# A new stage order for a transformer block in one kernel: attention of the last chunks ahead of feed-forward products

### What does this kernel compute?

```python
mod = (silu(c) @ wmod).reshape(2, 6, 1, -1)
sa, ca, ga, sb, cb, gb = (mod[:, i] for i in range(6))
ga = (2 * (ga >= 0) - 1) * maximum(abs(ga), 0.25)      # gb alike
h = layernorm(x) * (1 + ca) + sa
q, k, v = split(conv3(h, conv_w) + conv_b, 3, axis=-1)  # 128 wide each
qh, kh, vh = (t @ w_t + b_t for t in (q, k, v))         # 16 heads of 64
p = softmax(causal(qh * 64 ** -0.5 @ kh.T))             # in blocks of 128 positions
x = x + ga * (((p @ vh) @ wo + bo) @ proj_w + proj_b)
h = layernorm(x) * (1 + cb) + sb
top2 = softmax(h @ router_w.T), two largest, normalised # combine: S x 16
delta = einsum('bse,bsr,eor->bso', combine, h @ A.T, B)
x = x + gb * (h @ base_w.T + base_b + 0.5 * delta)
```

### Which lines change?

The string `SCHEDULE` is written anew from its first to its last line; no other line of the kernel changes. Every stage stands in it once, as before. The convolution is listed in finer pieces (of 3 to 36 matmuls, in multiples of 3). From chunk 5 on, projections and attention of chunks 6 and 7 stand somewhat earlier against feed-forward products of chunks 5 and 6. The core of the diff is the first lines and the last third:

```diff
-        rp:0:0 ht:0:0 sil:0:0 na:0:0 na:1:0 halo:0:0 nb:0:0 nb:1:0 ht:0:1 row:0:0 cols:0:0 ht:1:0 ht:1:1 hs:0:0
-        hs:0:1 hs:1:0 hs:1:1 sp:0:0 sp:0:3 c:0:18 vb:0:0 sp:0:1 sp:0:4 sp:0:2 vb:0:1 halo:1:0 na:2:0 c:0:36 halo:2:0
-        c:0:18 row:0:2 nb:2:0 qk:0:4 qk:0:5 cols:0:2 c:0:18 sp:0:6 sp:0:5 c:0:18 qk:0:1 qk:0:3 pick:0:1 v:0:1 qk:0:0
-        qk:0:6 pick:0:0 qk:0:7 v:0:3 qk:0:2 m:0:0 hs:2:0 hs:2:1 s:0:0 ht:2:0 ht:2:1 e:0:0 lt:0:0 pj:0:0 row:0:3
-        pk:0:0 nz:0:0 na:3:0 v:0:0 m:0:1 s:0:1 ph:0:0 c:1:27 v:0:2 nb:3:0 na:4:0 c:1:9 nz:0:1 c:1:9 e:0:1 c:1:27
+        rp:0:0 sil:0:0 ht:0:0 na:0:0 na:1:0 nb:0:0 nb:1:0 row:0:0 cols:0:0 hs:0:0 hs:0:1 sp:0:0 ht:0:1 ht:1:0 hs:1:0
+        halo:0:0 ht:1:1 halo:1:0 hs:1:1 c:0:6 vb:0:0 sp:0:1 c:0:6 c:0:6 sp:0:2 sp:0:4 sp:0:5 vb:0:1 na:2:0 sp:0:3 c:0:21
+        c:0:12 c:0:6 c:0:9 c:0:3 c:0:3 halo:2:0 row:0:2 sp:0:6 qk:0:4 qk:0:5 lt:0:0 nb:2:0 c:0:18 cols:0:2 c:0:3 qk:0:1
+        c:0:15 qk:0:0 pick:0:0 pick:0:1 qk:0:6 v:0:1 m:0:0 qk:0:3 s:0:0 hs:2:0 hs:2:1 ht:2:0 ht:2:1 e:0:0 pj:0:0 row:0:3
+        nz:0:0 v:0:2 qk:0:2 na:3:0 qk:0:7 ph:0:0 m:0:1 s:0:1 nb:3:0 v:0:0 c:1:12 lt:0:1 na:4:0 c:1:27 nz:0:1 e:0:1
...
-        m:6:0 sp:0:15 gh:3:1 nz:5:3 qk:6:6 nz:6:0 ra:0:5 s:6:0 qk:6:2 e:6:0 pv:5:1 fl:3:0 ph:5:3 m:6:1 l2a:4:0
-        gbb:4:0 s:6:1 c:7:9 qk:6:3 pv:5:2 c:7:18 l2b:4:0 e:6:1 c:7:9 qk:6:7 sp:0:16 ph:6:0 fl:3:1 pv:5:3 m:6:2 s:6:2
-        hs2:4:0 qk:7:1 e:6:2 nz:6:1 v:6:2 v:6:0 wo:5:0 rb:3:0 c:7:9 ph:6:1 c:7:27 xr:5:0 lr:4:0 nz:6:2 xr:6:0 v:6:3
-        ro:4:0 s:6:3 pr:5:0 pr:5:1 m:6:3 rw:4:0 qk:7:4 l2a:5:0 ph:6:2 G:4:0 qk:7:5 qk:7:2 fb:4:1 e:6:3 pv:6:0 qk:7:0
-        fb:4:0 nz:6:3 G:4:1 v:6:1 qk:7:7 gh:4:0 m:7:0 pv:6:1 ph:6:3 l2b:5:0 nz:7:0 s:7:0 qk:7:6 e:7:0 hs2:5:0 qk:7:3
-        m:7:1 c:7:36 pv:6:2 s:7:1 gh:4:1 ph:7:0 fl:4:0 e:7:1 pv:6:3 lr:5:0 nz:7:1 ro:5:0 rw:5:0 wo:6:0 s:7:2 m:7:2
-        ph:7:1 G:5:0 pr:6:0 pr:6:1 e:7:2 nz:7:2 l2a:6:0 v:7:0 fl:4:1 s:7:3 gh:5:0 m:7:3 l2b:6:0 ph:7:2 e:7:3 G:5:1
-        hs2:6:0 fb:5:1 fb:5:0 nz:7:3 v:7:2 pv:7:0 gh:5:1 gbb:5:0 v:7:1 pv:7:1 ph:7:3 fl:5:0 v:7:3 lr:6:0 xr:7:0
-        ro:6:0 rw:6:0 G:6:0 pv:7:2 fl:5:1 G:6:1 pv:7:3 gh:6:0 gbb:6:0 wo:7:0 pr:7:0 pr:7:1 l2a:7:0 l2a:7:1 fb:6:0
-        l2b:7:0 l2b:7:1 hs2:7:0 fb:6:1 hs2:7:1 gh:6:1 fl:6:0 lr:7:0 ro:7:0 lr:7:1 fb:7:0 fb:7:1 ro:7:1 rw:7:0 rw:7:1
-        G:7:0 gbb:7:0 G:7:1 gh:7:0 gh:7:1 fl:6:1 fl:7:0 fl:7:1
+        qk:6:5 wo:4:0 G:3:1 xr:4:0 e:5:3 c:6:21 c:6:15 pv:5:0 pr:4:0 m:6:0 s:6:0 ph:5:2 gh:3:1 pv:5:1 nz:5:3 qk:6:2
+        pr:4:1 nz:6:0 sp:0:15 e:6:0 v:6:0 ra:0:5 ph:5:3 fl:3:0 m:6:1 qk:6:7 l2a:4:0 s:6:1 pv:5:2 qk:6:6 ph:6:0 gbb:4:0
+        fl:3:1 l2b:4:0 sp:0:16 c:7:3 c:7:15 e:6:1 pv:5:3 c:7:3 c:7:15 hs2:4:0 m:6:2 v:6:3 s:6:2 e:6:2 nz:6:1 rb:3:0
+        nz:6:2 ph:6:1 qk:7:1 c:7:6 xr:5:0 c:7:3 c:7:21 wo:5:0 v:6:2 c:7:6 s:6:3 lr:4:0 ro:4:0 m:6:3 rw:4:0 qk:7:5 e:6:3
+        pr:5:0 pr:5:1 fb:4:1 G:4:0 l2a:5:0 nz:6:3 ph:6:2 G:4:1 qk:7:0 pv:6:0 qk:7:4 v:6:1 fb:4:0 gh:4:0 qk:7:2 pv:6:1
+        m:7:0 l2b:5:0 ph:6:3 nz:7:0 s:7:0 qk:7:6 e:7:0 c:7:6 hs2:5:0 qk:7:7 c:7:30 m:7:1 pv:6:2 xr:6:0 gh:4:1 gbb:5:0
+        ph:7:0 s:7:1 fl:4:0 e:7:1 qk:7:3 nz:7:1 pv:6:3 lr:5:0 ro:5:0 v:7:2 s:7:2 wo:6:0 rw:5:0 m:7:2 v:7:0 pr:6:0 pr:6:1
+        ph:7:1 e:7:2 G:5:0 nz:7:2 l2a:6:0 gh:5:0 fl:4:1 s:7:3 m:7:3 ph:7:2 l2b:6:0 e:7:3 G:5:1 hs2:6:0 gbb:6:0 nz:7:3
+        pv:7:0 fb:5:1 fb:5:0 gh:5:1 fl:5:0 pv:7:1 v:7:1 ph:7:3 lr:6:0 ro:6:0 rw:6:0 v:7:3 G:6:0 pv:7:2 fl:5:1 xr:7:0
+        pv:7:3 G:6:1 gh:6:0 wo:7:0 pr:7:0 l2a:7:0 pr:7:1 fb:6:0 l2a:7:1 fb:6:1 l2b:7:0 hs2:7:0 l2b:7:1 hs2:7:1 gh:6:1
+        fl:6:0 lr:7:0 ro:7:0 lr:7:1 ro:7:1 rw:7:0 rw:7:1 G:7:0 G:7:1 fb:7:0 fb:7:1 gh:7:0 gbb:7:0 gh:7:1 fl:6:1 fl:7:0
+        fl:7:1
```

More of the change, by code:

```diff
@@ L70, in bass_adaln_block @@
[L70 to L89, removed]
@@ L90, in bass_adaln_block @@
-        gbb:3:0 c:6:36 pv:4:1 qk:5:6 m:5:1 fl:2:0 nz:5:0 s:5:1 nz:5:1 e:5:1 pv:4:2 fl:2:1 lr:3:0 s:5:2 ht:7:1 ph:5:0
-        hs:7:1 ra:0:4 ro:3:0 m:5:2 e:5:2 rw:3:0 rb:2:0 qk:6:4 pv:4:3 sp:0:14 fb:3:1 fb:3:0 qk:6:0 G:3:0 qk:6:1
-        ph:5:1 s:5:3 nz:5:2 xr:4:0 m:5:3 v:5:0 wo:4:0 gh:3:0 G:3:1 qk:6:5 e:5:3 c:6:36 pv:5:0 pr:4:0 pr:4:1 ph:5:2
-        m:6:0 sp:0:15 gh:3:1 nz:5:3 qk:6:6 nz:6:0 ra:0:5 s:6:0 qk:6:2 e:6:0 pv:5:1 fl:3:0 ph:5:3 m:6:1 l2a:4:0
-        gbb:4:0 s:6:1 c:7:9 qk:6:3 pv:5:2 c:7:18 l2b:4:0 e:6:1 c:7:9 qk:6:7 sp:0:16 ph:6:0 fl:3:1 pv:5:3 m:6:2 s:6:2
@@ new lines, in bass_adaln_block @@
+        halo:0:0 ht:1:1 halo:1:0 hs:1:1 c:0:6 vb:0:0 sp:0:1 c:0:6 c:0:6 sp:0:2 sp:0:4 sp:0:5 vb:0:1 na:2:0 sp:0:3 c:0:21
+        c:0:12 c:0:6 c:0:9 c:0:3 c:0:3 halo:2:0 row:0:2 sp:0:6 qk:0:4 qk:0:5 lt:0:0 nb:2:0 c:0:18 cols:0:2 c:0:3 qk:0:1
+        c:0:15 qk:0:0 pick:0:0 pick:0:1 qk:0:6 v:0:1 m:0:0 qk:0:3 s:0:0 hs:2:0 hs:2:1 ht:2:0 ht:2:1 e:0:0 pj:0:0 row:0:3
+        nz:0:0 v:0:2 qk:0:2 na:3:0 qk:0:7 ph:0:0 m:0:1 s:0:1 nb:3:0 v:0:0 c:1:12 lt:0:1 na:4:0 c:1:27 nz:0:1 e:0:1
+        c:1:21 c:1:3 pk:0:0 v:0:3 c:1:6 c:1:3 bias:0:0 pj:0:1 cols:0:1 m:0:2 qk:1:1 qk:1:4 ph:0:1 e:0:2 s:0:2 c:1:21
@@ new lines, in bass_adaln_block @@
+        c:1:15 nb:4:0 nz:0:2 m:0:3 pick:0:2 qk:1:0 qk:1:6 s:0:3 qk:1:2 e:0:3 pk:0:1 pick:0:3 ht:3:0 hs:3:0 nz:0:3 qk:1:5
+        v:1:2 pv:0:0 ph:0:2 v:1:0 m:1:0 qk:1:3 s:1:0 sp:0:9 pv:0:1 fbias:0:0 qk:1:7 halo:3:0 e:1:0 nz:1:0 ph:0:3 m:1:1
+        c:2:36 v:1:3 pv:0:2 pick:0:4 s:1:1 sp:0:8 c:2:15 c:2:9 c:2:6 e:1:1 hs:3:1 c:2:6 m:1:2 ht:3:1 v:1:1 nz:1:1 s:1:2
+        ph:1:0 pick:0:5 c:2:6 c:2:9 c:2:6 c:2:12 sp:0:7 e:1:2 lb:0:0 pv:0:3 c:2:3 nz:1:2 qk:2:0 s:1:3 m:1:3 qk:2:1
+        ph:1:1 qk:2:5 wo:0:0 qk:2:4 e:1:3 pr:0:0 pr:0:1 xr:0:0 l2a:0:0 pv:1:0 hs:4:0 hs:4:1 ht:4:0 halo:4:0 m:2:0 nz:1:3
@@ new lines, in bass_adaln_block @@
+        ht:4:1 ph:1:2 s:2:0 qk:2:7 v:2:0 qk:2:6 l2b:0:0 pv:1:1 e:2:0 lb:0:1 hs2:0:0 v:2:3 qk:2:2 s:2:1 m:2:1 ph:1:3
+        pv:1:2 sp:0:10 c:3:6 qk:2:3 nz:2:0 c:3:6 e:2:1 nz:2:1 xr:1:0 c:3:15 c:3:3 c:3:12 c:3:30 ph:2:0 qk:3:0 s:2:2
+        pv:1:3 v:2:2 lr:0:0 ro:0:0 m:2:2 rw:0:0 qk:3:1 na:5:0 wo:1:0 ra:0:0 qk:3:5 fb:0:0 G:0:0 pr:1:0 ph:2:1 nz:2:2
+        e:2:2 pr:1:1 l2a:1:0 m:2:3 qk:3:4 gh:0:0 v:2:1 l2b:1:0 nb:5:0 pv:2:0 e:2:3 nz:2:3 ph:2:2 s:2:3 ra:0:1 fb:0:1
+        c:3:6 c:3:6 c:3:15 c:3:9 hs2:1:0 hs:5:0 gbb:0:0 ht:5:0 sp:0:11 m:3:0 qk:3:2 pv:2:1 s:3:0 qk:3:3 G:0:1 qk:3:6
@@ new lines, in bass_adaln_block @@
+        e:3:0 fl:0:0 pv:2:2 ra:0:2 sp:0:12 ht:5:1 hs:5:1 halo:5:0 m:3:1 ph:2:3 s:3:1 gh:0:1 c:4:36 qk:3:7 nz:3:0 v:3:1
+        fb:1:0 e:3:1 ph:3:0 lr:1:0 nz:3:1 v:3:0 c:4:12 c:4:24 ro:1:0 pv:2:3 gbb:1:0 s:3:2 rw:1:0 m:3:2 v:3:2 sp:0:13
+        fl:0:1 e:3:2 qk:4:5 G:1:0 qk:4:0 qk:4:4 ph:3:1 gh:1:0 wo:2:0 G:1:1 s:3:3 nz:3:2 na:6:0 m:3:3 qk:4:1 v:3:3 fb:1:1
+        nb:6:0 rb:0:0 c:4:9 xr:2:0 halo:6:0 c:4:24 e:3:3 c:4:3 pv:3:0 ph:3:2 gh:1:1 s:4:0 pr:2:0 pr:2:1 m:4:0 hs:6:0
+        nz:3:3 l2a:2:0 ht:6:0 fl:1:0 na:7:0 e:4:0 nz:4:0 v:4:1 qk:4:6 ph:3:3 v:4:0 pv:3:1 s:4:1 l2b:2:0 m:4:1 c:5:6
@@ new lines, in bass_adaln_block @@
+        hs2:2:0 c:5:24 c:5:6 nb:7:0 nz:4:1 e:4:1 qk:4:3 qk:4:2 fl:1:1 qk:4:7 qk:5:1 rb:1:0 pv:3:2 v:4:3 ph:4:0 lr:2:0
+        ro:2:0 m:4:2 rw:2:0 e:4:2 s:4:2 v:4:2 c:5:9 xr:3:0 c:5:18 c:5:6 c:5:3 ph:4:1 c:5:15 c:5:15 c:5:6 pv:3:3 qk:5:4
+        G:2:0 G:2:1 ht:6:1 s:4:3 v:5:3 halo:7:0 hs:6:1 wo:3:0 nz:4:2 gh:2:0 qk:5:7 ht:7:0 m:4:3 fb:2:1 v:5:2 hs:7:0
+        qk:5:0 fb:2:0 ra:0:3 pr:3:0 pr:3:1 e:4:3 qk:5:5 gbb:2:0 l2a:3:0 qk:5:3 ph:4:2 pv:4:0 m:5:0 qk:5:2 hs2:3:0 s:5:0
+        c:6:6 c:6:9 nz:4:3 l2b:3:0 c:6:21 gh:2:1 e:5:0 m:5:1 ph:4:3 c:6:15 pv:4:1 fl:2:0 c:6:15 c:6:3 s:5:1 nz:5:0 c:6:3
@@ new lines, in bass_adaln_block @@
+        qk:5:6 qk:6:1 fl:2:1 gbb:3:0 ht:7:1 nz:5:1 rb:2:0 e:5:1 hs:7:1 qk:6:4 pv:4:2 lr:3:0 s:5:2 ph:5:0 pv:4:3 ro:3:0
+        m:5:2 ra:0:4 rw:3:0 v:5:1 e:5:2 v:5:0 qk:6:0 sp:0:14 fb:3:1 fb:3:0 s:5:3 qk:6:3 ph:5:1 G:3:0 m:5:3 nz:5:2 gh:3:0
+        qk:6:5 wo:4:0 G:3:1 xr:4:0 e:5:3 c:6:21 c:6:15 pv:5:0 pr:4:0 m:6:0 s:6:0 ph:5:2 gh:3:1 pv:5:1 nz:5:3 qk:6:2
+        pr:4:1 nz:6:0 sp:0:15 e:6:0 v:6:0 ra:0:5 ph:5:3 fl:3:0 m:6:1 qk:6:7 l2a:4:0 s:6:1 pv:5:2 qk:6:6 ph:6:0 gbb:4:0
+        fl:3:1 l2b:4:0 sp:0:16 c:7:3 c:7:15 e:6:1 pv:5:3 c:7:3 c:7:15 hs2:4:0 m:6:2 v:6:3 s:6:2 e:6:2 nz:6:1 rb:3:0
```

### What does the profiler show before the change?

One profiled execution on the slowest core, in us unless ns is written; L12 is line 12 of the kernel. 1 busy time (PEld: TensorE's weight loads), 2 busy tenths in 40 slices (PEclk: granted clock), 3 DMA queues, 4 the chain that ended last, 5 costly groups with the idle time before them and its releaser, 6 DMA issues.

```text
span 452.4 us, 11387 instructions
## 1 busy us (share of the span) xinstructions
PE 430.0 (95%) x4284; PEld 285.9 (63%) x4284; DVE 346.8 (77%) x695; ACT 300.7 (66%) x976; POOL 237.1 (52%) x301
## 2 busy tenths in 40 slices
PE   8799998999899999999999999999999999988986
PEld 6368586678577667675767585585685664444432
DVE  4678989999996889788877774589957877845741
ACT  2626668998996899757677665698678786731210
POOL 5010360315664752673778327645549668977351
PEclk9899999999999999999999999999999999999999
DMA  8994355252564368752675455557483584873542
GB/s 315 406 400 181 109 172 141 49 92 51 120 116 117 62 146 195 139 125 46 134 154 127 98 100 89 140 147 129 91 164 48 99 166 88 147 136 70 117 88 75
DMA packets 128006, 60.91 MB, mean 135 GB/s; under 512 B 117808, under 2 KB 118064, under 8 KB 127568
## 3 DMA queue, kind: packets, MB, share of 16 engines
q1 hardware_dynamic: 127808, 60.17, 56.3%
q10 hardware_dynamic: 144, 0.02, 0.1%
HBM read 26.63 MB, written 4.19 MB: 68 GB/s over the span
## 4 chain that ended last, share of the span: by engine, by line
PE 63%; DVE 13%; ACT 6%; DMA 5%; POOL 4%; SPq 4%; issue 3%; ACTq 0%; POOLq 0%; DVEq 0%
PE F L1030 16%; PE C L1160 15%; PE C L1030 11%; DMA gT<-g 4%; PE W L1030 4%; PE S L1206 3%; PE W L1223 3%; PE S L1030 2%; ACT prob L702 2%; SPq L472 2%; DVE nm L914 2%; SPq L455 2%; DVE p L920 2%; PE F L1074 2%; DVE qk L900 2%
## 5 line engine op out<-in xcount | busy, mean ns | idle before, releaser
L1160 PE MATMUL C<-hT,cw 128*128 128x256 f16 x864 | 101.9, 275 | 2.0 <-ACT cw L636 1.3
L576 POOL TENSOR_TENSOR prob<-prob,rinv 128x1024 f32<-128x1024 f32 x32 | 61.5, 1928 | 64.9 <-DVE rinv L925 52.2
L1160 PEld LDWEIGHTS C<-hT,cw 128*128 128x128 f16 x864 | 83.6, 99 | 16.8 <-issue 2.4
L702 ACT ACTIVATE prob<-S,nms 128x128 f32<-128x128 f32 x256 | 90.4, 378 | 1.2 <-DVE p L920 0.2
L1030 PE MATMUL F<-btw,gT 128*128 128x512 f16 x336 | 74.9, 379 | 0.3 <-DMA gT<-g 0.2
L675 ACT ACTIVATE qk<-C,bqk 128x256 f16<-128x256 f32 x128 | 52.7, 490 | 15.0 <-PE C L1030 13.9
L900 DVE SCALAR_TENSOR_TENSOR qk<-C,bqk,qk 128x256 f16<-128x256 f32 x128 | 54.2, 474 | 7.4 <-ACT qk L675 7.3
L1030 PEld LDWEIGHTS F<-btw,gT 128*128 128x128 f16 x336 | 32.4, 98 | 38.7 <-DMA gT<-g 1.0
L702 ACT ACTIVATION_READ_ACCUMULATOR prob<-S,nms 128x1 f32 x256 | 55.5, 217 | 0.0
L1030 PE MATMUL C<-cv,pw 128*128 128x256 f16 x384 | 49.5, 273 | 2.3 <-DVE v L908 1.3
L920 DVE SCALAR_TENSOR_TENSOR p<-prob,p 128x1024 f16<-128x1024 f32 x32 | 42.6, 1330 | 8.1 <-ACT p L711 7.7
(11 more groups left out here) (196 smaller groups left out, 721.8 us busy)
## 6 DMA issues: line engine op xcount, KB each, us to landing
xa<-in_x_dram SPq DMA_DIRECT2D x10, 512.0 KB, 4.2
xb<-in_x_dram SPq DMA_DIRECT2D x6, 512.0 KB, 4.8
wmb<-in_wmod_dram SPq DMA_DIRECT2D x1, 3072.0 KB, 19.2
out_dram<-xb SPq DMA_DIRECT2D x12, 256.0 KB, 2.4
cw_raw<-in_cw_dram SPq DMA_DIRECT2D x3, 768.0 KB, 10.9
raw<-in_cw_dram SPq DMA_DIRECT2D x3, 768.0 KB, 4.8
wma<-in_wmod_dram SPq DMA_DIRECT2D x4, 512.0 KB, 6.9
bt_raw<-in_btw_dram SPq DMA_DIRECT2D x2, 1024.0 KB, 6.8
```

The costliest lines, as they stand in the source:

```text
L576: nc.gpsimd.tensor_tensor(prob[:, i % 2], prob[:, i % 2], rinv[:, i % 2].unsqueeze(2).broadcast_to([P, 8, P]), ALU.mult).then_inc(p_normal, 1)
L702: ins = nc.scalar.activation(prob[:, i % 2, h], S[i % len(S)][h // 4][:, (h % 4) * P:(h % 4 + 1) * P], ACT.Exp, bias=nms[:, i % 2, h:h + 1 ...
L1160: ins = nc.tensor.matmul(bank_c[:, 0:CH], cw[:, i, a, c, tap, :], hT[:, j % 2, b, c, OWN - 1 + tap:OWN - 1 + tap + CH], start=step == 0, s ...
```

### How long did it take before?

| | before |
|---|---|
| time, median of 3 runs | 455.51 us (454.08 to 455.94) |
| profiled execution: span from first to last instruction | 452.4 us |
| granted TensorE clock, mean share of full speed | 0.995 |
| TensorE matmul (PE) busy | 430.0 us, 95% |
| VectorE (DVE) busy | 346.8 us, 77% |
| ScalarE (ACT) busy | 300.7 us, 66% |
| GpSimd (POOL) busy | 237.1 us, 52% |
| chain that ended last | TensorE 63%, VectorE 13%, ScalarE 6%, DMA 5% |

### What happened to the run time?

The edit cost 0.88% of the run time.

| | before | changed |
|---|---|---|
| time, median | 454.79 us (453.94 to 455.94, 4 runs) | 458.98 us (458.83 to 459.36, 4 runs) |
| ratio to before, 95% interval | | 1.0088 (1.0057 to 1.0119) |
| profiled execution: span | 452.4 us | 457.1 us |
| the same execution by the timer of the runs | not known | 458.90 us |

The account below looks back on a forecast made before the run. TensorE, busy for 430.0 us or 95% of the span, was taken as the bound. Gains of 1.5 + 0.5 + 1.0 = 3.0 us, with 0 for the middle, were shaved to 2.6, giving 452.9 us, range 449.8 to 456.6.

Parts of the forecast that it names:

- the middle: Where chunks 6 and 7 gain attention earlier: few TensorE waits to remove, so 0 us with a wide error.
- The start: First convolution: weight scaling ahead of chunk 1's transpose copies and finer pieces remove about 1.0 us of 1.33 and 0.67.
- The tail: Last chunk's routing and expansions: 2.0 us expected, 1.5 from moved GpSimd additions and 0.5 from interleaved layer norm statistics.
- the wait before the last expert products: Kernel end: GpSimd's additions go behind the second expansion, removing about 1.5 us of TensorE's 2.07 us wait.
- interleaving the statistics with the projection: Last chunk: first block's layer norm statistics among second block's projection, removing 0.5 of the 0.81 us routing wait.
- The way to be slower that was named: Last two chunks' softmax ahead of freeing convolution PSUM banks: about 1 us more at several borders, 458.5 us; slower 0.17.

### Why was the prediction wrong?

**The cause of the measured outcome.** The changed kernel took 458.98 us against 454.79 us. The new order wins at the start and loses more behind it, because it puts VectorE operations that read two operands from SBUF beside GpSimd operations, where short ones take several times their usual time, and TensorE waits for what stands behind them in VectorE's order. The one place that a run has priced is near 332 us: four splits of router weights take 3.99 us instead of 4 x 0.29 us beside a GpSimd addition of 2.50 us and the 1.27 us of GpSimd's next one, and TensorE waits 2.25 us. With that GpSimd addition alone moved behind 36 convolution matmuls and a few stages, the splits left where they are, the kernel took 454.99 us, 4.0 us less, at a ratio to before of 1.0032 (1.0009 to 1.0055) instead of 1.0088 (1.0057 to 1.0119), 2.5 us by the ratios; with the splits moved instead it took 455.48 us. Not much of this is the wait itself. In the profiled executions TensorE was 1.96 us earlier right behind it, but only 0.61 us at the last chunk's attention output; 3.3 us are two stretches at half clock that were missing. That the wait near 332 us draws such stretches later on is made likely, not proved, by the executions told below.

**The step that failed: the middle was priced at nothing.** The prediction gave 0, "with a wide error", to everything between the start and the last chunk's routing, on the ground that TensorE had few waits there to remove. That says what could be won, not what could be lost: by the traces, read at equal TensorE work, the middle cost 4.1 us. With the new start alone the kernel took 451.62 us, so the rest of the new order costs 7.4 us. The traces put 1.5 us of loss near 166 us, 1.2 us near 216 us, 2.4 us near 332 us and 3.8 us behind 400 us (3.3 of these by half clock), and about 1 us of gain between them. Moving the GpSimd addition gives back 4.0 of the 7.4 us (2.5 of 7.1 by the ratios to before); the 3.4 us between its 454.99 us and 451.62 us have no run of their own. At the first place the same contact of VectorE and GpSimd is seen in the changed kernel's timeline, and near 207 us, ahead of waits of 0.66 and 0.47 us at 216 and 218 us, it is seen too:

```profile
158.23 5.25 DVE L874 SCALAR_TENSOR_TENSOR cw<-raw,modT,cw 128x384 f16<-128x384 f32 x4
158.62 2.90 POOL L586 TENSOR_TENSOR h<-xn,h 128x512 f16<-128x512 f32 x2
161.48 3.12 POOL L592 TENSOR_TENSOR xb<-xb,gbBB 128x512 f32<-128x512 f32 x2
...
166.11 0.86 PE L1224 MATMUL W<-pt,v 128*64 128x128 f16 x24 [1.11 <-DVE oT L931]
```

```profile
206.14 3.48 POOL L572 TENSOR_TENSOR xb<-xb,gaPB 128x512 f32<-128x512 f32 x2 [2.53 <-DMA xb<-in_x_dram]
206.40 2.09 DVE L921 SCALAR_TENSOR_TENSOR p<-prob,p 128x1024 f16<-128x1024 f32 x1 [0.25 <-ACT p L712]
...
208.42 2.28 DVE L1014 TENSOR_TENSOR g<-G,g 128x1024 f16<-128x1024 f32 x1
```

The four splits of convolution weights took 2.20 us before and 5.25 us here; the two operations near 207 us usually take 1.22 us each. That these two places cost for the same reason is a reading of the trace and was not tried in a run of its own; that the waits at 216 and 218 us come from the contact near 207 us is a guess.

**The start: right in direction, too small.** The new start scales the first convolution weights ahead of some copies and lists the convolution in finer pieces. The prediction expected 1.0 us of it, from the waits of 1.33 and 0.67 us at the first convolution products. The new order is 3.3 us ahead after the start, and alone it took the kernel to 0.9932 (0.9913 to 0.9952) of the time before, 2.6 us. What was left out of the sum is that these waits stood around a stretch at half clock: 16 convolution matmuls took 3.49 us near 18 us, where the same matmuls follow each other at 0.11 us elsewhere (36 of them in 4.12 us near 218 us of the changed kernel), so about 1.6 us were clock, not wait. In the first 40 us of the changed kernel the granted clock is 1.00.

**The tail: 2.0 us expected, no gain measured.** The prediction took 1.5 us from the wait before the last expert products, since GpSimd's two additions would no longer stand between the expansions and slow the one-hot products, and 0.5 us from interleaving the statistics with the projection. Most of this came as told: the one-hot products fell from 2.42 to 0.49 us, and the wait for the second routing input from 0.81 to 0.32 us. Counted from the second routing product, VectorE's low part of the first block's expansion starts after 6.04 instead of 7.47 us, 1.4 us earlier. But it now meets the second expansion on GpSimd and takes 2.77 instead of 1.22 us, 1.55 us more, and it is on the chain: TensorE waited 2.32 instead of 2.07 us. With the new tail alone the kernel took 454.40 us, a ratio of 1.000 (0.998 to 1.002). The contention was not removed, only passed on to the next VectorE operation; the prediction had it in the row of the one-hot products and did not ask what the earlier expansion would collide with.

**The way to be slower that was named.** The prediction also told how the kernel could get slower: VectorE and ScalarE take the softmax of the last two chunks first, and TensorE waits about 1 us at several stage borders, giving 458.5 us. That this is near the measured 458.98 us is luck. The shape was right, VectorE reaching other work ahead of what TensorE waits for, but the work in front was a split of weights, long only because of GpSimd; near 332 us it made one wait of 2.25 us, and 3.3 us of the profiled execution were half clock.

**The half-clock stretches.** In its profiled execution the changed kernel has two on TensorE work (3.3 us), the kernel before one (1.6 us), so 1.7 us of the 4.7 us of span are clock there; the prediction has no term for it. In the medians this share is not known, since most executions of the kernel before have a mean granted clock of 0.992 or less and the changed kernel has 0.993. When the waits of the tail were filled with matmuls that nobody reads, both stretches there went, one came behind the wait near 332 us, and the time stayed at 458.65 us. When that wait was taken away, through GpSimd's addition, no stretch fell on TensorE work in the profiled execution. The other executions point the same way: in the eight of the two kernels with the new start and this wait (the whole change, with and without filled waits) the mean granted clock was never above 0.995; in the 27 of the three without it (the new start alone, the splits moved, the addition moved) it was 0.998 or more in 15. Which wait draws a stretch in a given execution remains open.

**Which operations are slowed.** The two-input low parts of the probabilities grew from 1330 to 1461 ns in the mean; the low parts of q and k, with one operand in PSUM, stayed at 474 and 472 ns. The page "SBUF — State Buffer" of the Trainium skill (section "Who interferes with whom") states that VectorE instructions with two SBUF inputs contend with GpSimd instructions that read SBUF, while others of VectorE's with one such input at most outside its two-port modes do not. The same page of the Trainium skill (section "SBUF: two separate sides") states that the one of the two that starts later is fully blocked. By that rule the trace agrees: near 328 us three splits that started 0.05 to 0.07 us behind a GpSimd instruction ended 0.10 us after its end.

### What carries over to other kernels?

An engine that hardly waits in a stretch has little to win there and much to lose: price a new order by the collisions it can make, not only by the waits it can remove. When stages are re-dealt, look at which VectorE operations with two SBUF operands fall beside GpSimd operations, and at what stands behind them in VectorE's order. A total of busy time that rises at equal instruction counts (here 346.8 to 358.6 us) shows that operations collide, but not what it costs: the kernel with the addition moved still has 355.6 us and took 454.99 instead of 458.98 us. What counts is the one collision that TensorE waits behind, and moving one entry of the list can remove it. Exchange whole sections of two orders where both have dealt out the same stages, but read the seam's waits before believing the sum.

### What did the hardware show that was not expected?

- Short VectorE operations suffer most: of four of 0.29 us, three took 1.30 to 1.32 us, each as long as the GpSimd instruction of 1.27 us beside it. A short one with a single tensor input was held as well: the one-hot products of 128x16 took 1.20 and 1.31 us beside GpSimd's additions in the kernel before, 0.29 us without.
- TensorE's granted clock fell to half behind single waits of 1.4 to 2.3 us in kernels whose TensorE was busy for 94 to 95% of the span, for about 1.65 us of lost matmul time each; waits as long (1.42 and 2.28 us, with GpSimd's addition moved) drew no fall in another execution. The falls differ between executions of one kernel. With GpSimd's addition moved, seven executions with a mean clock of 0.998 or more took 454.7 to 455.3 us, three with 0.993 to 0.996 took 456.7 to 457.9 us. So most of this kernel's spread goes with the clock.
